# Image 0 before head 0's weights, and the first image's pairs and the last tiles rearranged

### Which function is being tuned?

```python
# x: (8, 32, 32, 256), W_qkv: (256, 4*3*256), W_out: (4*256, 256), all float32
xf = x.reshape(B, -1, C)                                   # B=8 images, 1024 tokens, C=256
qkv = jnp.einsum('bnc,cd->bnd', xf, W_qkv).reshape(B, -1, h, 3 * C)
q, k, v = jnp.split(qkv, 3, axis=-1)                       # 4 heads
atten = jnp.einsum('bihd,bjhd->bijh', q, k) * C ** (-0.5)
atten = jax.nn.softmax(atten, axis=2)
res = jnp.einsum('bijh,bjhd->bihd', atten, v).reshape(B, -1, h * C)
res = jnp.einsum('bnd,dc->bnc', res, W_out) + b_out
return (res + xf).reshape(B, H, W, C)
```

### What does the change do?

Image 0's two loads are issued ahead of head 0's. Head 0's second turned weight is copied by ScalarE and no more by VectorE; the image's maximum is turned into its column between head 0's two turned weights, and VectorE makes the image's scale and its first two quarters ahead of the maximum of A of head 0, whose column comes behind head 1's turned weights. TensorE begins with 25 transposes of the identity, before 13. In the first image VectorE's low part 1 of the queries (q_low) is made in the unit before; head 0's m_product comes ahead of product "7"; the four m_parts stand in other units. In the last pair two value tiles move to other places, and at the end each tile has its own signal, and each tile of the last half its own store.

```diff
@@ -169,7 +169,7 @@
 
         const_ready = sem("const_ready")
         w_turned = sem("w_turned")
-        w_kept_act, w_kept_dve = sem("w_kept_act"), sem("w_kept_dve")
+        w_kept_act = sem("w_kept_act")
         a_made, m_made = sem("a_made"), sem("m_made")
         a_high, a_split = sem("a_high"), sem("a_split")
         m_kept, m_high, m_split = sem("m_kept"), sem("m_high"), sem("m_split")
@@ -213,6 +213,7 @@
         qs_high, qs_split = sem("qs_high"), sem("qs_split")
         y_made, y_high, y_split = sem("y_made"), sem("y_high"), sem("y_split")
         out_made, added = sem("out_made"), sem("added")
+        last_made = sem("last_made")
         inv_ready, fac_ready = sem("inv_ready"), sem("fac_ready")
 
         pool_begun = sem("pool_begun")
@@ -238,9 +239,9 @@
             def load_head(h):
                 sp.dma_start(wqk[:, :, h, :], wsrc[:, :, h, 0:2 * C]).then_inc(w_in[h], 16)
 
-            load_head(0)
             for n in range(2):
                 sp.dma_start(x_res[:, 4 * n:4 * n + 4, :], x_dram[0][:, 4 * n:4 * n + 4, :]).then_inc(x0_in[n], 16)
+            load_head(0)
             for h in range(1, HEADS):
                 load_head(h)
             for i in range(4):
@@ -360,13 +361,18 @@
 
             base = 1 + GT * 2 * HEADS * (B - 1)
             slot = (B - 1) % SLOTS
-            for half in range(2):
-                sp.wait_ge(added, base + GT * (2 * HEADS - 1 + half))
-                for n in range(2):
-                    t = tile_of(half, 2 * n)
-                    sp.dma_start(out_dram[B - 1][:, t:t + 2, :],
-                                 x_res[:, slot * JT + t:slot * JT + t + 2, :]).then_inc(stored, 16)
-            sp.wait_ge(stored, 16 * (B - 1 + 4))
+
+            sp.wait_ge(added, base + GT * (2 * HEADS - 1))
+            for n in range(2):
+                t = tile_of(0, 2 * n)
+                sp.dma_start(out_dram[B - 1][:, t:t + 2, :],
+                             x_res[:, slot * JT + t:slot * JT + t + 2, :]).then_inc(stored, 16)
+            for q in range(GT):
+                sp.wait_ge(added, base + GT * (2 * HEADS - 1) + q + 1)
+                t = tile_of(1, q)
+                sp.dma_start(out_dram[B - 1][:, t:t + 1, :],
+                             x_res[:, slot * JT + t:slot * JT + t + 1, :]).then_inc(stored, 16)
+            sp.wait_ge(stored, 16 * (B - 1 + 6))
 
         @block.tensor
         def _(pe):
@@ -474,8 +480,8 @@
                     mm = pe.matmul(ps[:, bank, 0:C], y_t[:, l, c, q * P:(q + 1) * P], m_w[:, o:o + C],
                                    start=(c == 0 and (l, r) == (0, 0)),
                                    stop=(c == CT - 1 and (l, r) == (1, 0)))
-                if c == CT - 1 and q % 2:
-                    mm.then_inc(out_made, 1)
+                if c == CT - 1:
+                    mm.then_inc(last_made, 1)
 
             def weigh(k, half_of, t, c):
 
@@ -500,20 +506,19 @@
 
             pe.wait_ge(const_ready, 3)
 
-            for i in range(13):
+            for i in range(25):
                 pe.transpose(ps[:, 3, 0:P], ident[:], ident[:])
             pe.wait_ge(w_in[0], 16)
             turn_weights(4, 0, 0)
+            turn_column(0, 6)
             turn_weights(5, 0, 1)
-            pe.wait_ge(w_kept_act, 1)
-            pe.wait_ge(w_kept_dve, 1)
+            pe.wait_ge(w_kept_act, 2)
             a_product(0, 0)
-            turn_column(0, 6)
-            turn_column(1, 7)
             pe.wait_ge(w_in[1], 16)
             turn_weights(1, 1, 0)
             turn_weights(2, 1, 1)
-            pe.wait_ge(w_kept_act, 3)
+            turn_column(1, 7)
+            pe.wait_ge(w_kept_act, 4)
             a_product(3, 1)
 
             pe.wait_ge(first_summed, 4)
@@ -529,7 +534,7 @@
             q_bank(0, 0, 0, FIRST_BANKS[0])
             pe.wait_ge(a_kept, 1)
             q_bank(0, 0, 1, FIRST_BANKS[1])
-            pe.wait_ge(w_kept_act, 5)
+            pe.wait_ge(w_kept_act, 6)
             a_product(1, 2)
             pe.wait_ge(x_first[1], 32)
 
@@ -631,6 +636,8 @@
                 if u == 0 and sevens:
                     weigh_tiles(k - 1, half, (7,), 0).then_inc(y_made, 1)
                     weigh_tiles(k - 1, half, (4, 5, 6), 1)
+                elif u == 0 and last and half:
+                    weigh(k - 1, half, 2, 1)
                 elif u == 0 and later:
                     for t in (2, 3):
                         mm = weigh(k - 1, half, t, 1)
@@ -651,8 +658,13 @@
                 if u == 1 and (later or half):
                     weigh(k_of, 1 - half, 0, 1)
                 if first:
-                    pe.wait_ge(w_kept_act, 7)
+                    pe.wait_ge(w_kept_act, 8)
                     a_product(4, 3)
+                if not later and not half and u == 1:
+                    pe.wait_ge(wo_in, 16)
+                    pe.wait_ge(wv_kept, 1)
+                    pe.wait_ge(q_copied, 4)
+                    m_product(6, 0)
                 if not later and half and u == 0:
                     m_product(4, 2)
 
@@ -684,7 +696,9 @@
                     pe.wait_ge(qu_copied, 3 * seven(g) + COPY["u2"])
                     q_product(k + half, 1 - half, "7")
                     q_product(k + half, 1 - half, "4")
-                elif u == 0 and not (last and half):
+                elif u == 0 and last and half:
+                    weigh(k - 1, half, 3, 1).then_inc(y_made, 1)
+                elif u == 0:
 
                     if later:
                         pe.wait_ge(added, 1 + GT * (f - 2))
@@ -704,10 +718,7 @@
                         pe.wait_ge(q_joined, 4 * seven(g) + SUM["12"])
                     out_bank(k - 1, 1)
                 if not later and not half and u == 1:
-                    pe.wait_ge(wo_in, 16)
                     pe.wait_ge(wv_kept, HEADS)
-                    pe.wait_ge(q_copied, 4)
-                    m_product(6, 0)
                     m_product(5, 1)
 
                 pe.wait_ge(summed, 4 * n + SUM["22"])
@@ -860,18 +871,17 @@
                                accum_out=row_sum[:, half, q:q + 1]).then_inc(probs_ready, 1)
 
             keep(0, 4, 0, 0)
+            keep(1, 5, 0, 1)
+            act.wait_ge(x0_scale_ready, 1)
+            for i in range(4):
+                first_tile(i)
             keep(2, 1, 1, 0)
             keep(3, 2, 1, 1)
 
             act.wait_ge(a_made, 1)
             act.wait_ge(spread_ready, 2)
             act.activation(a_raw[0], ps[:, 0, :], ACT.Copy).then_inc(a0_kept, 1)
-            act.wait_ge(x0_scale_ready, 1)
-            first_tile(0)
-            first_tile(1)
             a_part(0)
-            first_tile(2)
-            first_tile(3)
             keep_a(1, 3)
             for b in range(4):
                 first_block(b)
@@ -981,11 +991,6 @@
                 ins.then_inc(dve_chain, 1)
                 dve.wait_ge(dve_chain, chain[0])
 
-            def keep(r, bank, h, m):
-                dve.wait_ge(w_turned, r + 1)
-                dve.tensor_copy(w_turn[:, m, h].rearrange("p s c -> p (s c)"),
-                                ps[:, bank, :]).then_inc(w_kept_dve, 1)
-
             def spread_max(i, base):
                 if i > 1:
 
@@ -1201,22 +1206,21 @@
                 return half_max[:, i:i + 1]
 
             dve.wait_ge(const_ready, 3)
-            keep(1, 5, 0, 1)
             for n in range(2):
                 dve.wait_ge(x0_in[n], 16)
                 ins = largest(part_max(n), image(0)[:, n * (IMAGE // 2):(n + 1) * (IMAGE // 2)])
             link(ins)
             link(dve.tensor_reduce(col(XF0), half_max[:, 0:2], AX.X, ALU.max))
             spread_max(0, XF0)
+            scale(0, XF0, 6, X_TOP).then_inc(x0_scale_ready, 1)
+            first_tile(0)
+            first_tile(1)
             dve.wait_ge(a_made, 1)
             link(largest(col(A0), ps[:, 0, :]))
             spread_max(1, A0)
-            scale(0, XF0, 6, X_TOP).then_inc(x0_scale_ready, 1)
             scale(1, A0, 7, A_TOP).then_inc(a_scale_ready, 1)
-            first_tile(0)
-            first_tile(1)
+            first_tile(2)
             a_part(0)
-            first_tile(2)
             first_tile(3)
             scores_of(XF0, 0, 1)
             dve.tensor_copy(a_power[:, 0:1], col(A0 + 1))
@@ -1267,8 +1271,8 @@
                 sevens = not (first_image and k < 2) and not (last and half)
                 if at != (0, 0, 0):
                     finish_unit(n - 1, 1 - half if u == 0 else half)
-                    if u == 0:
-                        q_low(f, half, 1, first_image and f < FIRST_SEVEN)
+                    if u == 0 and not first_image:
+                        q_low(f, half, 1, False)
                     probs_part(n - 1, 0)
                     if u == 1 and sevens:
                         q_join(f + 1, "12")
@@ -1289,6 +1293,8 @@
                     q_join(f + 1, "11")
                 if at in split_in:
                     c_part(*split_in[at])
+                if at in ((1, 1, 0), (1, 1, 1)):
```

(9 more changed lines are left out.)

### What did one profiled run look like?

One profiled execution on the slowest core, in us unless ns is written; L12 is line 12 of the kernel. 1 busy time (PEld: TensorE's weight loads), 2 busy tenths in 40 slices (PEclk: granted clock), 3 DMA queues, 4 the chain that ended last, 5 costly groups with the idle time before them and its releaser, 6 DMA issues. The chain is left out here.

```text
span 1613.9 us, 33789 instructions
## 1 busy us (share of the span) xinstructions
PE 1591.7 (99%) x8742; PEld 864.8 (54%) x8742; DVE 1268.4 (79%) x2646; ACT 1082.6 (67%) x1627; POOL 501.1 (31%) x592
## 2 busy tenths in 40 slices
PE   8999999999999999999999999999999999999998
PEld 5445555555555555555555555555555555555554
DVE  6789887787778787788777788787787787777774
ACT  5666766666667667667667667667667667666663
POOL 3256313433213433223433224333233433201100
PEclk9999999999999999999999999999999999999999
DMA  8467656555545654555645655555555554544553
GB/s 240 92 102 148 141 99 106 97 123 112 102 95 101 129 117 89 107 117 99 134 79 98 132 112 107 97 98 117 104 98 97 101 115 93 102 91 78 115 94 79
DMA packets 628259, 175.74 MB, mean 109 GB/s; under 512 B 604544, under 2 KB 627200, under 8 KB 628224
## 3 DMA queue, kind: packets, MB, share of 16 engines
q1 hardware_dynamic: 628224, 175.32, 54.7%
HBM read 16.91 MB, written 8.39 MB: 16 GB/s over the span
## 5 line engine op out<-in xcount | busy, mean ns | idle before, releaser
L491 PE MATMUL ps<-probs_t,x_nat 128*128 128x512 f16 x3072 | 733.7, 379 | 0.1
L415 PE MATMUL ps<-x_turn,q_t 128*128 (+1 forms) x2688 | 643.6, 379 | 9.8 <-DVE q_t L1121 5.5
L491 PEld LDWEIGHTS ps<-probs_t,x_nat 128*128 (+1 forms) x3072 | 300.6, 98 | 324.1 <-issue 0.3
L1134 DVE TENSOR_TENSOR wqk<-score,wqk 128x1024 f16<-128x1024 f32 x256 | 362.1, 1418 | 137.6 <-ACT score L858 137.3
L415 PEld LDWEIGHTS ps<-x_turn,q_t 128*128 128x128 f16 x2688 | 262.0, 98 | 290.2 <-issue 8.9
L856 ACT ACTIVATE wqk<-score,exp_bias,exp_scale 128x1024 f16<-128x1024 f32 x256 | 316.4, 1236 | 124.7 <-DVE exp_bias L1196 124.6
L850 ACT ACTIVATE wqk<-ps 128x512 f32<-128x512 f32 x384 | 225.4, 587 | 256.6 <-PE ps L415 251.9
L858 ACT ACTIVATE score<-score,exp_bias,exp_scale 128x1024 f32<-128x1024 f32 x256 | 314.5, 1228 | 0.0
L1424 POOL TENSOR_TENSOR q_s<-q_s 128x256 f32<-128x256 f32 x63 | 46.5, 738 | 805.0 <-DVE q_s L1110 754.9
L1168 DVE CUSTOM_DVE_ANT_0 score<-wqk,ps 128x512 f32<-128x512 f32 x256 | 175.8, 687 | 120.8 <-ACT wqk L850 67.4
L1168 DVE CUSTOM_DVE_ANT_0 score<-wqk,ps,row_max 128x512 f32<-128x512 f32 x256 | 190.4, 744 | 24.9 <-DVE row_max L1168 20.3
(11 more groups left out here) (134 smaller groups left out, 971.2 us busy)
## 6 DMA issues: line engine op xcount, KB each, us to landing
probs_t<-wqk SPq DMA_TRANSPOSE x512, 3.1
x_res<-in_x_dram SPq DMA_DIRECT2D x7, 1024.0 KB, 5.8
out_dram<-x_res SPq DMA_DIRECT2D x7, 1024.0 KB, 4.6
wv<-in_x_dram SPq DMA_DIRECT2D x4, 1024.0 KB, 5.9
wqk<-in_L_conv_W_qkv_dram SPq DMA_DIRECT2D x4, 512.0 KB, 7.6
x_res<-in_x_dram SPq DMA_DIRECT2D x2, 512.0 KB, 5.8
wv<-in_L_conv_W_qkv_dram SPq DMA_DIRECT2D x2, 512.0 KB, 5.0
wo<-in_L_conv_W_out_dram SPq DMA_DIRECT2D x1, 1024.0 KB, 7.7
```

Source lines behind the costliest of these rows:

```text
L415: mm = pe.matmul(ps[:, bank, :], q_t[:, half, l, left, u * P:(u + 1) * P], x_blocks(k, g, r, n, c), start=(begin and (l, r) == (0, 0)), st ...
L491: mm = pe.matmul(ps[:, Y_BANK + c, :], lhs, probs_t[:, half_of, r, j, :], start=(j == 0 and (l, r) == (0, 0)), stop=(j == JT - 1 and (l, r ...
L1134: dve.tensor_tensor(probs_n[:, row, 1, :], score[:, row, :], probs_n[:, row, 0, :], ALU.subtract).then_inc(probs_split, 1)
```

### What were the times without the change?

| what | value |
|---|---|
| time, median of 3 runs | 1615.95 us (1614.87 to 1617.23) |
| the profiled execution's own time | 1616.11 us, span 1613.9 us |
| TensorE (PE) busy | 1591.7 us, 99% |
| VectorE (DVE) busy | 1268.4 us, 79% |
| ScalarE (ACT) busy | 1082.6 us, 67% |
| GpSimd (POOL) busy | 501.1 us, 31% |
| mean granted clock of TensorE | 0.998 |

### What did the forecast say?

TensorE was taken as the bound, busy 1358.61 of 1360 us between 220 and 1580 us. Terms of 4.5 + 1.9 + 1.0 + 0.5 = 7.9 us saved gave 1608.0 us, range 1604.8 to 1612.5.

### Did it help?

The edit hardly moved the run time (-0.43%).

The changed kernel takes 1608.39 us (median of 7 runs, 1608.04 to 1612.56), the kernel before 1616.13 us beside it (1614.87 to 1617.23). The ratio is 0.9957, with a 95% interval of 0.9948 to 0.9967: 7.7 us faster, and inside the predicted range. The profiled execution took 1608.12 us, its span is 1606.0 us, against 1613.9 us: 7.9 us to be explained.

What follows compares the result with a forecast made beforehand.

Steps and rivals of the forecast that it cites:

- the low parts of the queries: In the first image's pairs, six TensorE waits for q_t, 5.5 us, mostly vanish with VectorE's work one unit earlier: 4.5 us.
- a filled gap: Head 0's m_product, 1.89 us long, runs in TensorE's single 2.3 us wait for a ScalarE copy: 1.9 us won.
- the start: Before the first queries at 21.05 us, the 0.94 us wait for the turned image goes: 1.0 us won.
- the end: After the last adds, one signal and one store per tile let the last store begin some 0.5 us sooner.
- the weight chain: At the start, head 0's weights land later and its column and scale queue later on TensorE; counted as about level.
- no instruction between 220 and 1580 us changes its place: Middle stretch of the kernel: nothing moves there, so gains or losses lie before 220 us and in the last few microseconds.
- The way to the other side: Head 0's late weights cost 3 us or more, moved VectorE work adds waits: about 1619 us; chance of slower 0.03.

### Why was the prediction right in its sum and wrong in its terms?

The prediction said 1608.0 us and faster with a chance of 0.90; the kernel took 1608.39 us. Its terms were 4.5 us for the low parts of the queries and 1.9 us for a filled gap, 6.4 us for the first image's pairs together, 1.0 us for the start and 0.5 us for the end. The two traces, lined up product by product, give 2.7 us for the pairs, 1.7 us of it by the clock, 2.9 us for the start and 2.3 us for the end.

**The main cause is the start: image 0 is turned sooner, and TensorE, at the whole clock, is ready for it.** With the start alone put back (the order of loads, copies and scales, and 13 transposes of the identity in place of 25) the kernel took 1612.21 us, 3.8 us more than the changed kernel's 1608.39 us, half of the gain. With the end alone put back the one run at a clock of 1.000 took 2.1 us more, and with the first image's pairs put back the runs at 1.000 took 0.4 us more. That is 6.3 of 7.7 us. The remaining 1.4 us is close to what the kernel before loses by half the clock behind its 2.3 us wait for ScalarE: 22 products took 6.45 us there from 43.44 us on, and 4.76 us at the whole clock, 1.69 us less. No run shows this part by itself.

**The start, 1.0 us predicted, 2.9 us in the traces.** The prediction took off the 0.94 us wait for the turned image and held the weight chain to be about level. Both readings were near: the wait is gone, and head 1's eight weight products begin at 13.71 us, before at 14.06 us. What it left out, the step that failed, is how long TensorE's work between there and the queries takes. The eight products took 3.43 us before, at half the clock, and 1.99 us after. So the 2.89 us are 0.35 us for an earlier begin, 1.44 us for the clock, and 1.10 us at the wait for the image. These are not three independent gains. In the old order the queries waited for the image, turned by transposes issued from 16.22 us on, and began at 21.05 us whether the eight products took 3.43 us or, with the start put back, 3.62 us. In the new order the transposes are issued from 11.73 us on and nothing waits for them, so TensorE's own row of work sets the time, and there the clock counts in full: with 13 transposes of the identity and all else as changed the queries began at 20.68 us, not 18.16, and the kernel took 1611.05 us, 2.7 us more. The sooner image opens the gain and the whole clock collects it. The prediction gave the 12 further transposes no price at all, and it did not use the granted clock of the kernel before, 0.92 in the mean of the first 21 us and 0.50 from 14 to 16 us. The Trainium skill (TensorE: Matmul & The Clock Gate, Part 1, What's actually happening) says that the throttled clock is the default state and that activity releases it. The traces agree: with 13 transposes ahead of them head 0's eight products took 3.69 us, with 25 they took 1.99 us.

**The filled gap, 1.9 us predicted.** The 2.3 us wait for ScalarE did shrink to 0.6 us by moving head 0's m_product into it. But the next queries began only 0.09 us sooner than with the product put back (47.16 and 47.25 us), since TensorE then met a new wait of 1.33 us for head 1's split weights. The step that failed is the one that took a filled gap as time won at the end, without following TensorE to its next wait. What the move can bring was not foreseen: in the kernel before, the clock fell behind this gap, for 1.69 us. With the product put back, runs at a clock of 1.000 took 1607.95 and 1608.42 us, no more than the changed kernel, and runs at 0.998 and 0.999 took 1610.33 to 1611.45 us. That the clock fell behind the gap in these is inferred, as they have no trace.

**The low parts of the queries, 4.5 us predicted, nothing measured.** The six waits for q_t, 5.5 us, did fall to 0.8 us. In their place came 2.7 us for a_c (the summed blocks of the weights A), 0.8 us for a row maximum and 1.3 us for a_w (head 1's split weights), and with this move alone put back the kernel took 1608.52 us, against 1608.39 us. The step that failed was the one that let VectorE absorb the work in its remaining idle time for 1 us of the 5.5. VectorE was full (23.80 of 25 us between 95 and 120 us), and that took the whole term: 4.8 us of waits where there had been 4.7 us. The moved work, 1.21 us long at 45.14 us, stood ahead of the low part of head 1's weights, and TensorE waited 1.33 us for just those. With all edits to the first image's pairs put back, the three runs at a clock of 1.000 took 1608.39 to 1609.09 us, 0.4 us more than the changed kernel's, middle against middle.

**The end, 0.5 us predicted, 2.3 us in the traces.** The prediction read only the last adds and stores. There it undercounted: the adds start 0.3 us sooner behind the last product and the last store carries one tile, not two, and no longer waits behind another of the same moment: 1.28 us together. And it passed over the last pair, where two moved value tiles fill a wait of 0.91 us for a row maximum ahead of product 3: 0.99 us. The statement that no instruction between 220 and 1580 us changes its place was wrong here, near 1574 us.

**The way to the other side was partly real.** The prediction feared that head 0's weights, now behind the image's megabyte, would come late. In two profiled executions with the changed start (of the kernels with the end and with the first image's pairs put back) they came at 9.4 us and not at 7.7 to 8.1 us; TensorE was idle for 2.7 and 3.3 us behind its transposes, the clock fell to 0.50, and the first queries began at 22.28 and 22.89 us, later than the 21.05 us of the kernel before. Two of the seven runs of the changed kernel itself took 1612.39 and 1612.56 us at a mean clock of 0.998; that they are this case is inferred, as they have no trace. Even they stay below the kernel before (1614.87 us and more).

That wrong terms gave the right sum is luck, not method: the pairs were put 3.7 us too high, the start and the end together 3.7 us too low (1.9 and 1.8 us).

### What carries over to other kernels?

Read the granted clock in slices of 2 us wherever TensorE has been idle: where the clock falls behind a gap, the products there take longer (by 1.4 and 1.7 us here). Then ask whether TensorE or a wait sets the time behind them. At the old start a wait for the image did, and whether the eight slow products took 3.43 or 3.62 us changed nothing; once the image came sooner, 12 more transposes of the identity were worth 2.7 us. Before counting a removed wait as time won, follow the moved work on its new place: on an engine that was 95% busy it pushed back what stood behind it, and the next wait took the gain. And price a new order of loads by several runs, since the one load that everything waits for may come early in one and late in the next.

### What did the runs show of the hardware?

- Six kernels with the same order of loads had head 0's weights at 7.7 to 8.1 us in four profiled executions and at 9.4 us in two, while the maximum of the image, loaded ahead of them, always began at 4.4 to 4.5 us. In the kernel before and with the old start, where they are loaded first, they came at 5.1 to 5.2 us both times. Three of the four early ones are known to be from one chip and both late ones are from another, so the chip may have a part in it; the late case is not constant there either, since three of five runs with the first image's pairs put back read a clock of 1.000 and took at most 1609.09 us.
- Where TensorE's clock rises at the start differs from run to run: the 25 transposes, the same in each, took 5.12, 4.51, 5.59, 5.04 and 4.40 us. The Trainium skill (TensorE: Matmul & The Clock Gate, Part 1, What's actually happening) says that the point of the rise varies with the run, and these rows agree.
- The clock fell behind a gap of 2.3 us in some runs and not in others: in the profile of the kernel before it did, in that with m_product put back, with the same gap of 2.32 us, it did not.
- With q_low put back the clock also fell once in the middle of the first image, behind a 2.27 us wait for q_t; six products then took 2.51 us in place of 1.46 us:

```profile
123.28 2.51 PE L421 MATMUL ps<-x_turn,q_t 128*128 128x512 f16 x6 [2.27 <-DVE q_t L1126]
```

- The clock column reads 1.00 at the very start, where the durations are those of the lower level (3.69 us for eight products, against 3.62 us at a shown 0.50). There the durations say more than the column. The kernel with 13 transposes shows how little the mean says: its five runs at 1.000 took 1610.55 to 1611.72 us, its two at 0.998 took 1611.05 and 1611.34 us.
